# Order of fills and turns on TensorE, and of emptying and copying on ScalarE, in a two-layer graph attention kernel

## The diff under test

On TensorE the fills of a slot move ahead of the turn of weights. On ScalarE the exponential and the emptying of fills move ahead of the copy of the turned weights. The slots, lags, banks, waits and all instructions stay as they are.

```diff
@@ TensorE, in each slot, after scores(u)
                 u = plan.lagged(a, LAG_COS)
                 if u and u.kind == "Y":
                     cosines(u)
+                for key in plan.fills[a]:
+                    fill(key)
                 u = plan.lagged(a, LAG_TURN)
                 if u:
                     turn_weights(u)
-                for key in plan.fills[a]:
-                    fill(key)
@@ ScalarE, in each slot
             for k, s, a in plan.walk():
-                if plan.lagged(a, LAG_TURN):
-                    copy_turned(plan.lagged(a, LAG_TURN))
                 if plan.unit_at[a]:
                     exp(plan.unit_at[a])
                 for key in plan.fills[a]:
                     if plan.out[key][0] == "act":
                         empty(key)
+                if plan.lagged(a, LAG_TURN):
+                    copy_turned(plan.lagged(a, LAG_TURN))
                 for task, g, part in plan.steps[a]:
                     step(task, g, part)
```

## The computation

```python
h = relu(layernorm(x))                                   # layer 0: 4 heads of 64
sim = where(adj, (h @ Wq) @ (h @ Wk).T * 64 ** -0.5, -max)
x = x + softmax(sim) @ (h @ Wv) @ Wo + bo

h = relu(layernorm(x))                                   # layer 1: 8 heads of 32
m = h @ map_w.T + map_b
n = m / norm(m)                                          # per head
scores = where(adj, NEG, (m @ q_w.T + q_b) @ (m @ k_w.T + k_b).T / sqrt(32))
adj_w = (n @ n.T * ~adj > 0.1) * softmax(scores) * keep  # keep: one factor a row
Ax = adj_w @ (h @ gcn_map_w.T + gcn_map_b) @ gcn_W.T
x = x + relu(Ax / (adj_w.sum(-1) + 1))
```

## The kernel as it stood

| what | value |
|---|---|
| time, median of 3 | 1596.66 us (1596.43 to 1599.52) |
| profiled execution: own time, span | 1601.45 us, 1599.7 us |
| TensorE (PE) busy | 1495.7 us, 94% of the span |
| its weight loads (PEld) busy | 1179.7 us, 74% |
| ScalarE (ACT) busy | 1135.4 us, 71% |
| VectorE (DVE) busy | 1094.4 us, 68% |
| GpSimd (POOL) busy | 991.6 us, 62% |
| granted clock of TensorE | 0.993 |
| chain that ended last | PE 57%, POOL 22%, ACT 10%, issue 8%, DVE 2% |

### One profiled run, no edit

The page is one execution under the profiler, slowest core; times in us unless marked ns, Lnnn a source line. Parts: engine busy times, 40 slices in busy tenths (PEclk is TensorE's granted clock), DMA queues, the critical chain, the costliest instruction groups (busy, mean ns, idle before and its releaser), DMA issues.

```text
span 1599.7 us, 43839 instructions
## 1 busy us (share of the span) xinstructions
PE 1495.7 (94%) x15660; PEld 1179.7 (74%) x15660; DVE 1094.4 (68%) x3423; ACT 1135.4 (71%) x2696; POOL 991.6 (62%) x1298
## 2 busy tenths in 40 slices
PE   6988999999999999999999999999999999999897
PEld 5766778777777777778777777777778777777765
DVE  5535767667577776767667577676767667577787
ACT  3543777777767777777777777777777777778587
POOL 3566774857667575774847667575774847664520
PEclk9999999999999999999999999999999999999999
DMA  4004323242222333233233212333223233213250
GB/s 132 15 15 169 114 111 121 110 146 112 98 72 106 146 120 116 71 120 118 108 146 115 108 58 106 146 120 119 77 114 117 107 146 117 107 37 137 96 224 15
DMA packets 88965, 173.25 MB, mean 108 GB/s; under 512 B 12464, under 2 KB 55984, under 8 KB 88752
## 3 DMA queue, kind: packets, MB, share of 16 engines
q1 hardware_dynamic: 88752, 170.46, 28.6%
HBM read 27.81 MB, written 8.39 MB: 23 GB/s over the span
## 4 chain that ended last, share of the span: by engine, by line
PE 57%; POOL 22%; ACT 10%; issue 8%; DVE 2%; DMA 0%; POOLq 0%; DVEq 0%; ACTq 0%
PE work L464 14%; PE turn L444 13%; PE score L478 7%; ACT prob L777 5%; PE score L490 5%; PE work L518 4%; PE score L485 4%; POOL parts L903 4%; POOL prob L954 4%; PE work L602 4%; PE work L524 4%; POOL inv_norm L931 3%; PE work L444 3%; POOL parts L901 2%; POOL h_low L903 2%
## 5 line engine op out<-in xcount | busy, mean ns | idle before, releaser
L645 DVE CUSTOM_DVE_ANT_0 prob<-score,mask_sb 128x512 f32<-128x512 f32 x768 | 522.3, 683 | 338.1 <-PE score L485 209.4
L786 ACT COPY prob_t<-turn 128x512 f32<-128x512 f32 x768 | 448.0, 585 | 281.9 <-PE turn L444 279.8
L777 ACT ACTIVATE prob<-prob,row_min 128x512 f32<-128x512 f32 x768 | 561.4, 731 | 112.6 <-DVE row_min L645 108.4
L444 PE MATMUL turn<-ident,prob 128*128 128x128 f32 x3072 | 467.6, 275 | 55.0 <-POOL prob L954 39.2
L444 PEld LDWEIGHTS turn<-ident,prob 128*128 128x128 f32 x3072 | 370.2, 140 | 168.0 <-POOL prob L954 60.7
L657 DVE SCALAR_TENSOR_TENSOR prob<-score,prob 128x512 f32<-128x512 f32 x512 | 350.7, 687 | 8.0 <-PE score L490 4.0
L954 POOL TENSOR_SCALAR prob<-prob,sum 128x512 f32<-128x512 f32 x256 | 177.5, 696 | 103.1 <-DVE sum L653 94.7
L485 PE MATMUL score<-stacks 128*128 128x512 f32 x512 | 236.9, 463 | 1.2 <-DVE row_min L645 1.1
L490 PE MATMUL score<-stacks 128*128 128x512 f32 x512 | 219.8, 437 | 0.9 <-DVE prob L657 0.7
L478 PE MATMUL score<-k_parts,q_parts 64*128 64x512 f32 x1024 | 153.9, 419 | 1.6 <-DVE k_parts L712 1.6
L777 ACT ACTIVATION_READ_ACCUMULATOR prob<-prob,row_min 128x1 f32 x768 | 150.4, 196 | 0.0
(11 more groups left out here) (107 smaller groups left out, 2219.5 us busy)
## 6 DMA issues: line engine op xcount, KB each, us to landing
stacks<-parts SPq DMA_DIRECT2D x384, 256.0 KB, 2.5
stacks<-parts SPq DMA_DIRECT2D x256, 128.0 KB, 2.5
tok<-x_dram SPq DMA_DIRECT2D x16, 512.0 KB, 3.5
adj_raw<-adj_dram SPq DMA_DIRECT2D x32, 256.0 KB, 4.7
x_kept<-x_dram SPq DMA_DIRECT2D x16, 512.0 KB, 4.1
out_dram<-x_kept SPq DMA_DIRECT2D x16, 512.0 KB, 2.9
tok_v<-wq_dram SPq DMA_DIRECT2D x1, 256.0 KB, 4.1
tok_v<-wk_dram SPq DMA_DIRECT2D x1, 256.0 KB, 4.9
```

The lines of the kernel that those rows point to most:

```text
L444: return nc.tensor.transpose(dst, src, ident[:, :])
L645: nc.vector.tensor_tensor_reduce(out=prob[:, r, :], in0=score_bank[plan.score_ring[u.n] % SCORE_BANKS][:, :], in1=(mask0, mask1)[layer][:, ...
L777: nc.scalar.activation(prob[:, r, :], prob[:, r, :], ACT.Exp, bias=row_min[:, r:r + 1], scale=-1.0, accum_out=total).then_inc(exped, 1)
L786: nc.scalar.copy(prob_t[:, u.n % TURN_RING].rearrange("p c q -> p (c q)"), turn_bank[u.n % 2][:, :]).then_inc(turn_copied, 1)
```

## A guess before measuring

The prediction took TensorE to set the pace. A cost of 40 to 50 us less a gain of about 30 made it 10 to 20 us slower: 1611 us, range 1574 to 1640.

## On the chip

Run time went up by 3.1%.

The changed kernel takes 1646.74 us (median of 4, 1645.69 to 1647.16) against 1597.01 us before: the ratio is 1.0307, 95% interval 1.0289 to 1.0325, so 3.1% or about 50 us slower. The profiled execution has a span of 1645.4 us, 45.7 us more than before.

What follows compares the result with a forecast made beforehand.

Steps and rivals of the forecast that it cites:

- the likelier side: Whole kernel: slower than before, chance 0.60, against 0.32 faster and 0.08 the same.
- TensorE sets the pace and no work is removed: Steady stretch: TensorE busy 382.46 of 400 us; the change can only win part of the 4.4% standing still, or add.
- The gain: Turns on TensorE: of 39.2 us waiting for GpSimd's weights, 20 to 25 us go, and a few more in the start.
- its two reasons: At turns: a fill ahead covers the wait; on ScalarE the exponential no longer stands behind a copy waiting for a turn.
- The cost: ScalarE's copy stands behind its own slot's exponential, costing turn and pv about a slot of slack: 40 to 50 us.
- the estimate of 2.5 to 3.5: Cost in us per body of about 96 us, where slots before pv hold no fill; 40 to 50 us over 15 bodies.
- three of about 1.4 us: Some three places a body where slots before pv hold no fill; in the example TensorE stands about 1.4 us.
- The way to the other side: Stalls at pv let GpSimd and VectorE catch up, the 39.2 us vanish, pv rarely stalls: about 1575 us; faster 0.32.

## Review

### Why the prediction was wrong in size

The measured outcome, 1646.74 us, lies above the range of 1574 to 1640 us; slower was the likelier side in it. In what follows a turn is TensorE's transpose of a unit's weights, a copy is ScalarE's copy of the turned weights, pv is the product that reads these copies, a fill is other work between the units, and a body is a stretch of 48 slots, about 96 us.

The main cause is the exponential ahead of the copy of the turned weights in ScalarE's slot. With the whole change kept and only the exponential moved behind the copy, and so behind the emptying of fills too, the kernel took 1546.05 us: the place of that one instruction costs 101 us. The rest of the change, fills ahead of the turn on TensorE with their emptying ahead of the copy on ScalarE, is a gain of 51 us against 1597 us. The changed kernel is the sum of both, 50 us slower.

**TensorE sets the pace and no work is removed.** This held: TensorE's busy time went from 1495.7 to 1491.8 us, and its idle time rose from 104.0 to 153.6 us, which covers the loss.

**The gain: fills cover waits for GpSimd's weights, 20 to 25 us and a few more, about 30 us in the sum.** These waits fell by 29.8 us, from 39.2 to 9.4 us, so the size was right, but by luck: of its two reasons one failed and the other was not needed. Fills ahead of the turn raised these waits to 49.3 us with ScalarE's order left as it was, and changed nothing with ScalarE's new order, 9.1 and 9.4 us. The exponential ahead of the copy brought them to 26.8 us by itself, but with fills and emptyings ahead and the exponential behind the copy they were 6.8 us. The piece that goes with low waits is one that the prediction gave no part in this, the emptying of fills ahead of the copy: in the two pairs of kernels that differ in it alone they fell from 49.3 to 6.8 us and from 26.8 to 9.1 us, though in the second pair, where turns stand ahead of fills, 37.0 us of waits for the weights that VectorE selects came in their place.

**The cost: a copy loses a slot of slack to the exponential in front of it, 40 to 50 us.** The mechanism was right, and this is the step that failed, as a term that was too small: TensorE's waits for turned copies rose by 72.1 us, from 14.5 to 86.6 us. The sum priced pv in the steady bodies and nothing else.
- That part came out: the pv that it priced, of layer 0 with layer 1 beside it, waited 43.1 us in all where it had waited nothing, and 6.2 us in two bodies, so 3.1 us a body against the estimate of 2.5 to 3.5. These were four places a body of about 0.8 us. The prediction had three of about 1.4 us, which make 4.2 us, and took less without saying why.
- The turns, which read a bank that the copy has to leave, were named and given nothing in the sum. Their waits for copies rose by 14.4 us, from 13.7 to 28.1 us.
- The end was given nothing. The last stretch, where layer 1 of the last graph runs with hardly a fill to hide behind, became 13 us longer for the same 745 matmuls; pv waited 15.4 us for copies there, 0.8 us before, so 14.6 us more.

Another 7.3 us came from pv waiting for ScalarE to empty a bank, which had no term in the sum: the emptying, too, stands behind the exponential.

**The way to the other side: pv rarely stalls because fills give the copy time.** This did not happen: pv stood 43.1 us in 56 places, and in the last stretch 15.4 us in 11. Between a turn and the pv that reads its copy, ScalarE also waited for VectorE to mask the scores of which it takes the exponential; its waits there went from 108.4 to 318.3 us, while its waits for the turn went from 279.8 to 80.5 us. In one such place a turn ended at 636.30 us and its copy started at 638.02 us: ScalarE finished the copy before it at 636.74 us, waited 0.55 us for the masked scores and took the exponential.

The Trainium skill, in PSUM — Partial Sum Buffer, section Engine vs sequencer instructions, says that "ScalarE/VectorE/GpSimdE queues are strict FIFO". By that a ready copy can't pass an exponential that waits, and the trace agrees: for 1.28 of the 1.72 us between the turn's end and the copy's start ScalarE waited for the exponential or executed it.

**The halves.** The prediction took the two engines' orders as one step. TensorE's half alone took 1658.47 us: a fill made before the turn stayed in its bank while ScalarE waited at the copy for that turn, 457.8 us in all, and TensorE waited 19.4 + 15.0 + 6.8 us for banks. The same kernel with the emptying of fills moved ahead of the copy, and nothing else, is the one of 1546.05 us, 112 us faster. ScalarE's half alone took 1681.06 us; there TensorE waited 94.1 us for copies and 37.0 us for the weights that VectorE selects. The exponential alone put ahead of the copy in the kernel before took 1670.74 us, with 96.6 us of waits for copies, and the emptying moved ahead as well added another 10 us. So fills and their emptyings have to be moved together, and of the three pieces only the exponential's move did harm with either order of TensorE that was run.

What stays open is by what path the emptying ahead of the copy lowers the waits for GpSimd's weights. That GpSimd gets emptied fills sooner fits one pair, where its own waits for them fell from 196.7 to 85.2 us, but in the changed kernel they were 140.0 us, more than the 129.2 us before, and the weights came sooner all the same. Making the turn a slot earlier, to give pv its slack back, was no test of it: pv's waits went to 0.8 us, but the turns then waited 89.3 us for weights, and the kernel took 1683.50 us.

### What to carry to other kernels

When two engines hand work to each other in slots, write both orders side by side and keep the hand-overs in the same order on both; here fills moved ahead of the turn on one engine alone cost 60 us, and with their emptyings moved on the other 51 us were won. Then ask of each instruction moved ahead what it may wait for: an instruction that can stand for a third engine does not belong ahead of one that is ready and that the busiest engine reads next. Price such a move at every reader of the delayed result, and in the stretches at the end that have no other work to hide it.

### What the runs showed of the hardware that was not expected

TensorE's busy time in the profile is not a floor for work of the same instructions. With the same 15660 matmuls it was 1495.7 us before, 1475.2 us in the kernel with the exponential last and 1509.9 us in the kernel of before with the exponential ahead of the copy, at granted clocks of 0.993, 0.994 and 0.991. Of the 54.2 us by which the profiled span of the kernel with the exponential last is below that of before (1599.7 to 1545.5 us), 33.7 us are less idle time and 20.5 us less busy time. The weight loads went from 1179.7 to 1174.8 us between these two. The Trainium skill, in Perfetto Trace Analysis, section Identifying the Most-Contended Engine, says that the matmul busy share is not a good measure of how close a kernel is to the roofline, "because pipelined PE instructions look smaller in the trace", and has the share of the weight loads used instead, along with the share of the peak arithmetic that is reached. The trace agrees that the first depends more on the order of work: the busy time moved by 20.5 us and the weight loads by 4.9 us at equal work.
